# A six-block decoder on one core: a folded product in the scan, experts in two halves, graph chunks reordered

## What was changed

Scan: twelve matmuls on zeroed data run on TensorE before the input arrives; the two weights of the time step are multiplied with each other first (one transpose and one 128-column product, two small VectorE copies), so that the low-rank product and its copies fall out; the diagonal of the skip term is made on ScalarE, its product comes after the first broadcast, and the copies of the context columns go from VectorE to ScalarE.

Experts: both halves' attention, first norm and routing now come before the item loop; the keys are read from PSUM with their bias added in the product; the low half of each hidden value is made on VectorE; the first half's last norms are spread over items 10 to 14, with one inverse root worked out by VectorE arithmetic; masks and their picker have 128 rows instead of 8.

Graph: in a chunk's start the first exponentials come before the value copies and the third projection before value rows 6 and 7; the first batch's shares, its difference and mix, two turned tiles and one output product are moved into the last units. The value product of the fifth block runs at the end of the fourth.

```diff
-            for h in range(2):
-                act.wait_ge(low_psum, h + 1)
-                nc.scalar.copy(low[:, cols(h)], bank[4 + h][0:DT_RANK, :]).then_inc(low_ready, 1)
+            act.wait_ge(const_done, 1)
+            nc.scalar.activation(skip[:], g.ident[:], ACT.Copy, scale=vecs[:, 1:2]).then_inc(skip_ready, 1)
...
+            act.wait_ge(ct_psum, 2)
+            for h in range(2):
+                nc.scalar.copy(g.ct[:, cols(h)], bank[6 + h]).then_inc(ct_ready, 1)
...
+            pe.wait_ge(warm_ready, 1)
+            for i in range(12):
+                nc.tensor.matmul(bank[7], warm[:, 0:P], warm[:], start=True, stop=True)
             pe.wait_ge(const_done, 1)
             pe.wait_ge(loaded["x"], 16)
             transpose_rows(nc, pe, g.x, None, g.ident[:], bank, xt_psum)
             pe.wait_ge(loaded["w"], 48)
-            for h in range(2):
-                pe.wait_ge(xt_ready, 2)
-                nc.tensor.matmul(bank[2 + h], w_in[:], g.xt[:, cols(h)], start=True, stop=True).then_inc(u_psum, 1)
+            nc.tensor.transpose(bank[4][0:DT_RANK, 0:P], w_x[:, 0:DT_RANK], g.ident[:]).then_inc(fold_psum, 1)
+            pe.wait_ge(xt_ready, 2)
+            nc.tensor.matmul(bank[2], w_in[:], g.xt[:, cols(0)], start=True, stop=True).then_inc(u_psum, 1)
+
+            pe.wait_ge(fold_ready, 1)
+            nc.tensor.matmul(bank[5][:, 0:D], w_x_turned[:], w_dt[:], start=True, stop=True).then_inc(fold_psum, 1)
+            nc.tensor.matmul(bank[3], w_in[:], g.xt[:, cols(1)], start=True, stop=True).then_inc(u_psum, 1)
+            pe.wait_ge(fold_ready, 2)
             for h in range(2):
                 pe.wait_ge(u_ready, h + 1)
-                nc.tensor.matmul(bank[4 + h][0:DT_RANK, :], w_x[:, 0:DT_RANK], u[:, cols(h)],
-                                 start=True, stop=True).then_inc(low_psum, 1)
-            for h in range(2):
-                pe.wait_ge(low_ready, h + 1)
-                nc.tensor.matmul(bank[6 + h], w_dt[:], low[:, cols(h)], start=True, stop=True).then_inc(z_psum, 1)
+                nc.tensor.matmul(bank[6 + h], w_z[:], u[:, cols(h)], start=True, stop=True).then_inc(z_psum, 1)
             for h in range(2):
                 for m in range(2):
                     lo = DT_RANK + m * STATES
                     ins = nc.tensor.matmul(bank[2 * m + h][0:STATES, :], w_x[:, lo:lo + STATES], u[:, cols(h)],
                                            start=True, stop=True)
             ins.then_inc(bc_psum, 1)
-
-            pe.wait_ge(skip_ready, 1)
-            pe.wait_ge(low_ready, 2)
-            for h in range(2):
-                nc.tensor.matmul(sums[h], skip[:], u[:, cols(h)], start=True, stop=False)
...
+            nc.vector.memset(warm[:], 0.0).then_inc(warm_ready, 1)
             dve.wait_ge(xt_psum, 2)
             nc.vector.tensor_copy(g.xt[:, BANK:], bank[1]).then_inc(xt_ready, 1)
+            dve.wait_ge(fold_psum, 1)
+            nc.vector.tensor_copy(w_x_turned[:], bank[4][0:DT_RANK, 0:P]).then_inc(fold_ready, 1)
+            dve.wait_ge(fold_psum, 2)
+            nc.vector.tensor_copy(w_z[:], bank[5][:, 0:D]).then_inc(fold_ready, 1)
...
-            dve.wait_ge(ct_psum, 2)
-            for h in range(2):
-                nc.vector.tensor_copy(g.ct[:, cols(h)], bank[6 + h]).then_inc(ct_ready, 1)
+            dve.wait_ge(bc_psum, 1)
+            nc.vector.tensor_copy(halves(bm[:]), pair[0][0:STATES]).then_inc(b_taken, 1)
...
-            for t in range(N):
-                score_sums(0, t)
-            for t in (0, 1):
-                score_sums(1, t)
-            for t in range(N):
-                mix(0, t)
-            out_product(0)
-            for t in (2, 3):
-                score_sums(1, t)
+            for hf in range(HALVES):
+                for t in range(N):
+                    score_sums(hf, t)
+            for hf in range(HALVES):
+                for t in range(N):
+                    mix(hf, t)
+                out_product(hf)
             turn_h(0)
             route(0)
 
             hidden(0)
-            mix(1, 0)
+            turn_h(1)
             hidden(1)
-            mix(1, 1)
+            route(1)
             hidden(2)
             pe.wait_ge(const_done, 2)
             turn_mask(0)
             for m in range(3):
                 choose(m)
-            mix(1, 2)
-            mix(1, 3)
             second_bias(0)
             for m in range(3, ITEMS + 3):
                 if m < ITEMS:
                     hidden(m)
-                    if m not in (8, 9, 10):
-                        choose(m)
+                    choose(m)
+                if m == 4:
+                    turn_mask(1)
+                if m == 5:
+                    second_bias(1)
                 outputs(m - 3)
-                if m == 3:
-                    out_product(1)
-                if m == 6:
-                    turn_h(1)
-                if m == 7:
-                    route(1)
-                if m == 10:
-                    turn_mask(1)
-                    for ahead in (8, 9, 10):
-                        choose(ahead)
-                    second_bias(1)
...
             weights(0)
+            weights(1)
             copy_mixed(0)
-            weights(1)
             root(0, 0)
+            copy_mixed(1)
             split_h(0)
+            root(0, 1)
             exps(0)
+            split_h(1)
+            exps(1)
             for m in range(ITEMS):
                 gelus(m)
-                if m == 1:
-                    copy_mixed(1)
-                if m == 4:
-                    root(0, 1)
-                if m == 6:
-                    split_h(1)
-                if m == 7:
-                    exps(1)
-                if m == 11:
-                    root(1, 0)
-                if m == 13:
-                    root(2, 0)
+            root(2, 0)
             root(1, 1)
+            finish(0, range(N))
             root(2, 1)
-            finish(1)
+            finish(1, (2, 3))
...
-                nc.vector.tensor_tensor(sprod[hf][t][:], q_cols[:, hf, tile(t)].unsqueeze(1).broadcast_to([P, N, P]),
-                                        k_cols[:, hf, :].rearrange("p (s n) -> p s n", s=N), ALU.mult).then_inc(sprod_ready, 1)
+                    dve.wait_ge(q_ready, hf + 1)
+                    dve.wait_ge(qk_psum, 2 * hf + 2)
+                nc.vector.scalar_tensor_tensor(
+                    sprod[hf][t][:], k_bank[hf].rearrange("p (s n) -> p s n", s=N), given.b_qk_cols[:, 1:2],
+                    q_cols[:, hf, tile(t)].unsqueeze(1).broadcast_to([P, N, P]), ALU.add, ALU.mult).then_inc(sprod_ready, 1)
...
+                y = rstd[:, hf]
+                steps.step(nc.vector.tensor_scalar(bits[:], ve[:, hf].bitcast(I32), 1, None, ALU.logical_shift_right))
+                steps.step(nc.vector.tensor_scalar(y.bitcast(I32), bits[:], -1, 0x5F3759DF, ALU.mult, ALU.add))
+                for _ in range(3):
+                    steps.step(nc.vector.tensor_tensor(correction[:], y, y, ALU.mult))
+                    steps.step(nc.vector.scalar_tensor_tensor(correction[:], correction[:], -0.5, ve[:, hf], ALU.mult, ALU.mult))
+                    steps.step(nc.vector.scalar_tensor_tensor(y, correction[:], 1.5, y, ALU.add, ALU.mult))
...
+            def hidden_low(m):
+                dve.wait_ge(he_ready, m + 1)
+                if m >= 3:
+                    dve.wait_ge(w2_done, m - 2)
+                nc.vector.tensor_tensor(he_lo[m % 3][:], he[m % 2][:], he_hi[m % 3][:], ALU.subtract).then_inc(lo_ready, 1)
...
+            for hf in range(HALVES):
+                for t in range(N):
+                    score_products(hf, t)
+            for hf in range(HALVES):
+                take_peak(hf)
+                weigh(hf)
+                for t in range(N):
+                    value_products(hf, t)
             first_norm_begin(0)
             first_norm_end(0)
-            weigh(1)
+            first_norm_begin(1)
             h_low(0)
-            value_products(1, 0)
+            first_norm_end(1)
             top_begin(0)
-            value_products(1, 1)
+            h_low(1)
             top_end(0)
-            value_products(1, 2)
+            top_begin(1)
             mask_rows(0)
-            value_products(1, 3)
-            first_norm_begin(1)
-            first_norm_end(1)
-            h_low(1)
-            top_begin(1)
             top_end(1)
-            mask_rows(1)
-            last_norms(0)
-            last_norms(1)
+            for m in range(ITEMS):
+                hidden_low(m)
+                if m == 1:
+                    mask_rows(1)
+
+                if m == 10:
+                    second_rows(0)
+                if m == 11:
+                    statistics(1, 0)
+                if m == 12:
+                    less_mean(0, 2)
+                if m == 13:
+                    inverse_root(1, 0)
+                if m == 14:
+                    third_rows(0)
+            statistics(2, 0)
+            second_rows(1)
```

(159 more changed lines are left out.)

122 lines of the change are left out of this document (40 added, 82 removed).

## What the kernel has to compute

```python
# first block: selective scan
x_in = x @ w_in                                   # 128 -> 128
dt_low, Bm, Cm = split(x_in @ w_x, [64, 80])      # 64, 16 and 16 columns
dt = softplus(dt_low @ w_dt + b_dt) * (DT_MAX - DT_MIN) + DT_MIN
def step(h, inp):                                 # over 256 time steps
    dA = dtt[:, :, None] * A
    h = exp(dA) * h + einsum('bdn,bn,bd->bn', dA, bt, ut)[:, None, :]
    return h, einsum('bdn,bn->bd', h, ct) + Dp * ut
# third block: T=4, B=256, H=16, E=8
scores = einsum('tbhd,sbhd->bhts', q, k) * scale  # four by four for each row and head
h = layernorm(x + einsum('bhts,sbhd->tbhd', softmax(scores), v) @ out_w.T + out_b)
assign = max(top_k(softmax(h @ router_w.T + router_b), 2).indices)
for e in range(E):
    oe = gelu(h @ w1[e].T + b1[e]) @ w2[e].T + b2[e]
    out = where(assign == e, oe, out)
x = layernorm(x + layernorm(h + out))
# fourth block: 2 x 2 batches, 16 heads of 64
attn = softmax(causal(q @ k.T)); out = attn @ v; feats = v
adj = clip(attn + eye, 0, 1); deg = adj.sum(-1)
for l in range(2):
    feats = gelu(adj @ (feats @ gnn_w[l] + gnn_b[l]) / deg + feats)
out = layernorm((out + feats @ lin_w + lin_b) @ Wo)
# fifth block, narrow heads: value = ctx @ Wv
```

## Baseline

| what | us |
|---|---|
| median of the timed runs | 792.67 |
| the profiled execution's own time | 794.62 |
| its span in the profile | 792.9 |
| TensorE, VectorE, ScalarE, GpSimd busy | 653.1, 566.2, 479.0, 358.0 |
| first hardware scan begins | 27.23 |
| expert block: first instruction, last Gelu begins | 285.00, 363.16 |
| graph block: first projections copied (first chunk) | 385.81 |
| mean granted TensorE clock | 0.897 |

### Profiler output for the unedited kernel

How to read it: one execution, slowest core, us unless ns; L and a number is a source line. 1 busy time by engine, 2 the same in 40 slices (tenths; PEclk the granted TensorE clock), 3 DMA queues, 4 the chain that set the end, 5 groups by cost and what they waited for, 6 DMA issues and landing times. The chain is left out here.

```text
span 792.9 us, 19882 instructions
## 1 busy us (share of the span) xinstructions
PE 653.1 (82%) x8112; PEld 477.5 (60%) x8112; DVE 566.2 (71%) x1244; ACT 479.0 (60%) x754; POOL 358.0 (45%) x341
## 2 busy tenths in 40 slices
PE   6997689999999876983889798979979884999463
PEld 2333367778778766642657697847779882455223
DVE  4897678777786556565679778458975947688587
ACT  4573567777786541585768663458956343466466
POOL 6598377767764540242569700036850001455100
PEclk9899799999999886897889999989979997699776
DMA  7464500000000000000000000000000003300000
GB/s 250 162 211 149 166 2 3 2 3 3 2 3 3 3 1 0 2 1 0 1 1 2 2 1 2 2 1 1 2 2 2 2 1 102 113 1 2 1 0 28
DMA packets 19770, 24.50 MB, mean 31 GB/s; under 512 B 4488, under 2 KB 15952, under 8 KB 19680
## 3 DMA queue, kind: packets, MB, share of 16 engines
q1 hardware_dynamic: 19248, 23.23, 9.1%
q10 hardware_dynamic: 432, 0.01, 0.0%
HBM read 20.54 MB, written 2.69 MB: 29 GB/s over the span
## 5 line engine op out<-in xcount | busy, mean ns | idle before, releaser
L678 POOL TENSOR_TENSOR probs_lo<-probs,probs_hi 128x768 f16<-128x768 f32 x64 | 105.1, 1644 | 60.0 <-ACT probs L872 54.8
L929 DVE TENSOR_REDUCE max_cols<-banks 128x2 f16<-128x768 f32 x64 | 61.5, 961 | 19.9 <-PE banks L759 19.7
L871 ACT ACTIVATE probs_hi<-banks 128x768 f16<-128x768 f32 x64 | 51.9, 811 | 25.4 <-PE banks L781 25.0
L872 ACT ACTIVATE probs<-banks 128x768 f32<-128x768 f32 x64 | 51.5, 805 | 0.0
L2667 ACT ACTIVATE n_probs<-banks 128x1024 f32<-128x1024 f32 x32 | 32.8, 1024 | 30.1 <-PE banks L2585 30.0
L2521 POOL TENSOR_TENSOR n_max_diag<-n_identity_h,n_max_cols 128x512 f16<-128x512 f16 x32 | 33.3, 1041 | 36.2 <-DVE n_max_cols L2735 30.8
L1721 POOL TENSOR_TENSOR g_diag_products<-g_probs,identity_two 128x512 f32<-128x512 f32 x32 | 40.7, 1272 | 17.9 <-ACT g_probs L2059 13.2
L1714 POOL TENSOR_TENSOR g_values_lo<-g_values,g_values_hi 128x512 f16<-128x512 f32 x16 | 18.0, 1126 | 68.0 <-DVE g_values L2191 68.0
L800 PE MATMUL banks<-values_hi,probs_hi 128*128 128x65 f16 x384 | 42.2, 195 | 6.6 <-DVE out_normal L946 3.7
L2735 DVE TENSOR_REDUCE n_max_cols<-banks 128x2 f32<-128x512 f32 x64 | 41.0, 682 | 8.7 <-PE banks L2561 8.6
L2059 ACT ACTIVATE g_probs<-banks,g_negmax 128x256 f32<-128x256 f32 (+1 forms) x128 | 43.8, 437 | 0.1
(11 more groups left out here) (537 smaller groups left out, 2313.0 us busy)
## 6 DMA issues: line engine op xcount, KB each, us to landing
c_wide<-ssm_c_rows SPq DMA_DIRECT2D x8, 512.0 KB, 3.8
abs_z<-ssm_c_rows SPq DMA_DIRECT2D x4, 512.0 KB, 4.1
soft_tail<-ssm_c_rows SPq DMA_DIRECT2D x4, 512.0 KB, 4.6
w_all<-in_L_ffn_w_dram SPq DMA_DIRECT2D x2, 512.0 KB
narrow_parts<-nk_parts SPq DMA_DIRECT2D x6, 128.0 KB, 3.1
narrow_parts<-nq_parts SPq DMA_DIRECT2D x6, 128.0 KB, 2.6
nk_terms<-narrow_parts SPq DMA_DIRECT2D x2, 384.0 KB, 3.5
nq_terms<-narrow_parts SPq DMA_DIRECT2D x2, 384.0 KB, 4.4
```

Source lines behind the costliest of these rows:

```text
L678: nc.gpsimd.tensor_tensor(flat(e_lo[n % 3][:]), flat(e[n % 2][:]), flat(e_hi[n % 3][:]), ALU.subtract)\
L871: nc.scalar.activation(e_hi[n % 3][:], banks_of(("unit", n))[:, :, 0:KEYS], ACT.Exp, scale=DK ** -0.5)
L872: nc.scalar.activation(e[n % 2][:], banks_of(("unit", n))[:, :, 0:KEYS], ACT.Exp, scale=DK ** -0.5)\
L929: nc.vector.tensor_reduce(max_col[n % 2][:].rearrange("p (h n) -> p h n", h=2)[:, :, 0], row_banks[:, :, 0:KEYS], AX.X, ALU.max, negate=Tr ...
```

## Measured

The edit saved 4.0% of the run time.

The changed kernel took 761.18 us (median of 4 runs, 760.45 to 762.06) against 792.49 us (median of 4 runs, 790.60 to 794.78): a ratio of 0.9604, 95% interval 0.9577 to 0.9632, 31.3 us less. The forecast of 769.5 us (758 to 780) had the direction and the range right; it was 8.3 us too high.

A forecast was written before the change was run, and what follows sets the result against it. The prediction took chains across engines in program order as the limit; scan 4.5, experts 8.5, graph 12 and value product under 1 us sum to 25.5 us, discounted to 23: 769.5 us, 8 times in 10 between 758 and 780.

The forecast's parts named there:

- The graph, forecast at 12 us: Graph block: two chunk starts at 3 us each and two ends of the units at 3 us each, together 12 us.
- 3 us for each of the two starts: Graph, start of a chunk: ScalarE is held 3.16 us before the third projection; 3 us off each of two chunks.
- 3 us for each end: Graph, end of units: shares and first mix leave the chain to the first graph addition; 4 us each, taken as 3.
- VectorE, almost full in the units, would eat some of the ends' gain: Graph units: VectorE being almost full partly eats the 4 us of each end, so 3 us.
- The experts, forecast at 8.5 us: Expert block: faster uninterrupted item loop, less a later first Gelu and a longer tail; net 8.5 us.
- forecast 29: Expert loop, 40.6 us before: some 27 us at TensorE's pace, plus 2 us where spread norms delay low parts.
- forecast 2: Experts: first Gelu about 2 us later, since half 1's norm stands ahead of half 0's routing.
- forecast 1: Experts: the tail about 1 us longer.
- The scan, forecast at 4.5 us: Scan block: TensorE work ahead gives about 1.8 us, dropped low-rank product and copies about 2 us; 4.5 us in all.
- the lead of the first hardware scan: Scan: less work ahead of the first scan at 27.23 us; 4.5 us taken off the whole block.
- The discount: Whole kernel: the sum of 25.5 us cut to 23, since released work meets new waits.
- The rival named: Experts lose 5 us behind half 1's attention at lower clock, added VectorE work costs 3 us a chunk: 799 us; slower 0.02.

## Looking back

### Why the prediction was right, and where it was 8 us short

**The main cause.** The kernel became 31.3 us faster because chains of waits across engines at the seams of three blocks became shorter. Most of it is in the graph block (measured in the trace from its first statistics on VectorE to the output of its second chunk): with its old chunk order alone put back the kernel took 781.13 us instead of 761.18, and the block 277.8 us instead of 256.8. Some quarter of that part is TensorE's clock, which fell while TensorE waited. The experts gave 8 us, the scan about 3, the value product of the fifth block, moved to the end of the fourth, 0.5.

**The graph, forecast at 12 us, gave 21: the term that was mis-sized.** A chunk has a start (value rows and first scores, ahead of the 16 units) and an end (from the last units to the first graph addition). The forecast took 3 us for each of the two starts from one wait of 3.16 us on ScalarE ahead of the third projection, and 3 us for each end. With the starts alone put back the block was 12.6 us longer, so a start is worth 6.3 us; with the ends alone, 8.2 us, so an end is worth 4.1 us. The step that failed was to price a start by one of its waits. That wait was followed by another of 2.63 us on the same line and by products at half the clock. In the kernel before, the second wait, two stretches of 4 us of the first start and one of the second:

```profile
403.17 0.59 ACT L2045 CAST gqk_hi<-banks 128x512 f16<-128x512 f32 x1 [2.63 <-PE banks L1770]
...
396.00:400.00 4.00, 1.08 (x6) 0.55 (x6) 2.20 (x4) 1.31 (x4) 0.01 (x1) 0.75 0.00 0
400.00:404.00 4.00, 3.94 (x26) 2.85 (x26) 1.23 (x3) 1.12 (x3) 3.24 (x5) 0.50 0.00 0
...
532.00:536.00 4.00, 3.35 (x23) 2.26 (x24) 1.61 (x3) 1.37 (x5) 2.35 (x2) 0.50 0.01 4
```

TensorE, with 1.08 us of work in the 4 us from 396 us, was granted 0.50 in the next 4 us, that is 1.2 GHz and not 2.4. With the order changed every stretch of 4 us of both starts reads 1.00. When the old order was kept but TensorE was given extra products in its waits, the clock stayed at 1.00 there and the kernel took 774.90 us: 6.2 of the 20.0 us came back, and 4.6 of the 21.0 us of the block. The forecast never priced this part; that the result fell into the range although this term was little over half of what it measured is owed to the range's width. It did foresee that VectorE, almost full in the units, would eat some of the ends' gain; from the first to the last low half of chunk 1 the units took 47.3 us before and 47.7 after, so that cost half a microsecond. To the first graph addition an end became 3.2 us shorter (13.75 to 10.52 us in chunk 1), near the 3 us of the forecast.

**The experts, forecast at 8.5 us, gave 8.2 in the traces and 7.8 with the block put back.** The parts came near to what was argued: from the first Gelu to the last output the 16 items fell from 40.6 to 30.5 us (forecast 29), the first Gelu came 1.6 us later within the block (forecast 2), and what follows the last output was 0.3 us longer (forecast 1). The loop before held eight table loads of 1.28 us and a wait of 3.19 us for the second half's routing; after the change it held none of the loads, and its last eleven items came every 1.53 us. The Trainium skill, page ScalarE: Activation LUTs, section What ACT_TABLE_LOAD costs, gives about 1283 ns for one load, the same for every set; the 1.28 us of the rows agrees. The same section of the Trainium skill adds about 1380 ns of drain for each switch. The rows do not show it, and they decide: before the change a Gelu ended at 335.03 us, a load began at 335.04 us and the square root behind it at 336.34 us. One inverse square root taken on VectorE costs eleven instructions of about 0.17 us, 2.2 us at 349.2 to 351.3 us, while the item loop is still going on. What each of these parts is worth by itself was not tried.

**The scan, forecast at 4.5 us, gave about 3.** The forecast had the lead of the first hardware scan right (4.57 us earlier) and took it to hold to the end of the block. At full clock it does: in the quickest execution seen, TensorE was granted 1.00 until 28 us, the first scan came 5.0 us earlier than before the change and the last one 5.4. The changed kernel's own profile reads 0.70 in the 4 us from 24 us, and its last scan came 3.3 us earlier; in the two slowest executions, at 0.50 and 0.52 there and 0.50 up to 36 us, it came 0.5 us later than before. The change also put the skip product between the first and the second broadcast, so that VectorE waited ahead of the second scan for 1.54 us in the quickest of these executions, 3.18 us in the changed kernel's profile and 4.15 and 4.25 us in the slowest; before the change the second followed the first at once. At full clock that wait took nothing from the lead. So, as far as these executions show, what the forecast left out is a later fall of the clock. With the whole scan put back the kernel took 765.59 us. The place of the skip product was not tried by itself, so what it costs at the lower clock stays open.

**The discount and the risk.** The forecast took 25.5 us down to 23 because released work meets new waits. Nothing of the kind was seen outside the scan, so these 2.5 us are part of the 8.3 us that it was too high; the rest is the terms, which sum to 5.8 us less than the measured 31.3. The rival named had the expert block lose 5 us and VectorE's added work cost 3 us a chunk; the first Gelu came only 1.6 us later, the expert block gained 8.2 us, and the units of chunk 1 became 0.5 us longer.

### What to carry to other kernels

Price a seam between stages by the distance between the last instruction of the one and the first regular step of the other, in both engines' rows and with the granted clock of the stretch in between, and not by the single wait that is named there. Where TensorE stands still in such a seam, a reordering that fills the wait also holds its clock, and products on unread data show in one run roughly how much of the gain that is. When work is moved out of one gap, look for the instruction it is now in front of: the skip product, moved behind the first broadcast, now stands ahead of the second scan, which waited 1.54 us at full clock and up to 4.25 us at half. And when the gains of parts put back do not add up, look in the traces behind the changed code too: 2.8 and 3.0 us of the kernels with the experts and with the scan put back lay behind the graph block, in code that had not changed.

### What was not expected of the hardware

The same scan code left TensorE's clock at different levels at the same place. In the 4 us from 24 us on, the granted clock was 1.00 with the graph order put back, 0.70 in the changed kernel and 0.52 with the experts put back, and the last scan began at 60.96, 63.03 and 66.81 us. Three executions of one code, up to that point equal but for 1 us at the first scan, differ by 5.8 us at its end. A lower clock between 20 and 40 us is in all eight traces, the old scan's too (0.67 and 0.50 from 28 to 36 us before the change, 0.78 and 0.50 with the old scan put back); what differs with the new scan is when it begins and how long it lasts, from one stretch of 4 us at 0.57 to three at 0.50 to 0.52. The same was seen in the fifth block, in code that no kernel changed: a stretch of 10 us read 0.86 in the changed kernel, and 0.51 and 0.72 in two others (the scan and the experts put back), which took 3.0 and 2.8 us more from the graph block's output to the end. A gain of 3 us in the scan can't be read from one profile. The Trainium skill, page TensorE: Matmul & The Clock Gate, section What's actually happening, says that the clock is at 1.2 GHz when idle and rises with sustained work; the first twelve products agree (5.04 us for twelve of 512 columns, 0.42 us each, and then transposes in 1.04 us that took 1.94 us before). The granted clock of the rows does not show this first rise: it reads 1.00 from 0 to 20 us in both kernels, so there the level can be told from the durations alone. What decides the level at 24 us stays open; in the 4 us from 16 us on TensorE had 2.3 to 2.7 us of work in all six executions with the new scan.

With the old graph order put back in the changed kernel, both ends of the units ran at a granted clock of 1.00 and the block was still 277.8 us long, while the kernel before had 0.58 and 0.50 there and 277.7 us. From the first low half to the first graph addition of chunk 1 it took 60.3 us against 61.0 before, and 60.3 with the extra products as well. With only the ends put back, they ran at 0.52 to 0.84 and cost the block 8.2 us; at 1.00, as the difference between both parts and the starts alone put back, they cost 8.4 us. So the lower clock cost next to nothing in the ends; in the starts, holding it gave back 3.2 us. That VectorE's chain is what ends last in the ends is the likely reason, and was not tried.
